# Three stages in one block, a later place for two sines, and a new order and split of the key work

## The edit

The three functions no longer open a block of their own: each returns what its engines do, and one block runs them one after the other. The meetings between them are replaced by waits (`cond_copied` and `cond_moved` behind the projection, `um_copied` ahead of the convolution). VectorE makes the low parts of heads 0, 1 and 2, and head 0's products come in the order in which their parts are made. The functions of the tables move to later heads, the last two sines to heads 11 and 16, and 20 heads instead of 14 are written out ahead of the loop. In the attention, keys are turned ahead of queries with a semaphore of their own, the key blocks are split 3, 2, 3 instead of 4, 2, 2 over VectorE, GpSimd and ScalarE, and GpSimd's `hidden` stands behind its `blocks`. The Toeplitz loads share a semaphore by fours.

```diff
-        project_out(nc, t, m)
-        attend_own(nc, t, m)
+        conditioning = project_out(nc, t, m)
+        own_blocks = attend_own(nc, t, m)
...
-        convolve_and_feed(nc, t, m)
+        feed = convolve_and_feed(nc, t, m)
+        with nc.Block() as block:
...
+            @block.tensor
+            def _(pe):
+                conditioning.tensor(pe)
+                own_blocks.tensor(pe)
+                feed.tensor(pe)
...
# project_out
-    PEELED, PER = 14, 6
+    PEELED, PER = 20, 6
...
     gpsimd:
-            for h in range(2, PEELED):
+        for h in range(RING, PEELED):
                 split(h, h % 2, h % RING)
...
     tensor:
+        def multiply_in_order():
+
+            for weights, o, ready, count in ((wo_high, out_high, high_ready, 2), (wo_high, out_low, out_low_ready, 1), (wo_low, out_high, low_ready, 1)):
+                pe.wait_ge(ready, count)
+                for j in range(KT):
+                    for half in range(HT):
+                        ins = nc.tensor.matmul(bank(m, j * HT + half), exact(weights[:, 0, j * P:(j + 1) * P]),
+                                               exact(o[:, 0, half * 512:(half + 1) * 512]),
+                                               start=weights is wo_high and o is out_high, stop=False)
+            ins.then_inc(head_done, 1)
+
+        multiply_in_order()
+        for h in range(1, PEELED):
+            multiply(h, h % RING, False, False)
...
     vector:
-            for h in range(2):
+        for h in range(RING):
...
     scalar:
             functions = {
-                4: (("half_re", th, half_re, ACT.Tanh), ("mag_b", m.fac_b, mag_b, ACT.Exp), ("mag_a", m.fac_a, mag_a, ACT.Exp)),
-                6: (("sh", sh, arg_s, ACT.Sin), ("ch", ch, arg_c, ACT.Sin)),
-                8: (("ang_b", mag_b, ang_b, ACT.Sin),),
-                9: (("ang_a", mag_a, ang_a, ACT.Sin),),
-                12: (("ang_a2", cnt_a, ang_a, ACT.Sin),),
+            5: (("half_re", th, half_re, ACT.Tanh), ("mag_b", m.fac_b, mag_b, ACT.Exp), ("mag_a", m.fac_a, mag_a, ACT.Exp)),
+            7: (("sh", sh, arg_s, ACT.Sin), ("ch", ch, arg_c, ACT.Sin)),
+            9: (("ang_b", mag_b, ang_b, ACT.Sin),),
+            11: (("ang_a", mag_a, ang_a, ACT.Sin),),
+            16: (("ang_a2", cnt_a, ang_a, ACT.Sin),),
             }
...
-                if h == 1:
+            if h == 3:
                     act.wait_ge(ssm_in, 16 * 7)
                     nc.scalar.activation(dt, log_dt, ACT.Exp).then_inc(gen_s, 1)
                     nc.scalar.activation(a_re, log_a, ACT.Exp).then_inc(gen_s, 1)
# attend_own
-    BLOCKS_V, BLOCKS_P, BLOCKS_A = range(0, 4), range(4, 6), range(6, 8)
+    BLOCKS_V, BLOCKS_P, BLOCKS_A = range(0, 3), range(3, 5), range(5, 8)
...
     gpsimd:
+        pool.wait_ge(m.cond_copied, m.cond_parts)
+        pool.wait_ge(m.cond_moved, m.cond_parts)
...
                 root(tile)
-                hidden(tile + 1)
                 blocks(tile)
+            hidden(tile + 1)
...
     tensor:
-                for c in range(2):
+            for c, done in ((1, k_turned), (0, qk_turned)):
                     for k in range(KT):
                         ins = nc.tensor.transpose(bank(m, TR + c)[:, k * P:(k + 1) * P], norm[:, c, k * P:(k + 1) * P], m.ident)
-                ins.then_inc(qk_turned, 1)
+                ins.then_inc(done, 1)
...
+        pe.wait_ge(m.cond_copied, m.cond_parts)
+        pe.wait_ge(m.cond_moved, m.cond_parts)
             project(0, (0, 1))
...
     vector:
             def scale_keys(tile):
-                dve.wait_ge(qk_turned, tile + 1 + LEAD)
+            dve.wait_ge(k_turned, tile + 1 + LEAD)
# convolve_and_feed
     sync:
+        sp.wait_ge(m.um_copied, TILES + LEAD)
             sp.dma_start(raw, t["w_base"].rearrange("p k n -> p (k n)")).then_inc(weights_in, 16)
...
     tensor:
-                for g in range(BPT):
-                    s = BPT * q + g
-                    pe.wait_ge(m.toep_in[s % TOEP], 16 * (s // TOEP) + 16)
+            pe.wait_ge(m.toep_in[q % (TOEP // BPT)], 16 * BPT * (BPT * q // TOEP + 1))
...
+        pe.wait_ge(m.um_copied, TILES + LEAD)
             for q in range(TILES):
                 products(q)
```

More of the change, by code:

```diff
@@ new lines, in gpsimd, with split @@
+    def gpsimd(pool):
+        pool.dma_start(log_dt, row_of(t["log_dt"], S)).then_inc(ssm_in, 16)
+        for dst, name in ((log_a, "log_a"), (a_im, "a_imag"), (c_re, "c_re"), (c_im, "c_im")):
+            pool.dma_start(dst, t[name]).then_inc(ssm_in, 16)
+        pool.dma_start(tab[:, 0:SA + SB2], t["consts"][:, C_LA:C_LB + SB2]).then_inc(ssm_in, 16)
+        pool.dma_start(quarter, t["consts"][:, C_QTR:C_QTR + 1]).then_inc(ssm_in, 16)
+        def split(h, i, n):
+            pool.wait_ge(high_ready, 2 * h + 1)
+            out_row = out_t[:, bass.ds(h, 1), :].rearrange("p o n -> p (o n)")
+            nc.gpsimd.tensor_tensor(exact(out_low[:, n, :]), out_row, out_high[:, n, :], ALU.subtract)
+            pool.wait_ge(high_ready, 2 * h + 2)
+            if isinstance(h, int) and h == RING:
+                pool.wait_ge(low_ready, RING)
+            nc.gpsimd.tensor_tensor(exact(wo_low[:, n, :]), m.wo_raw[:, i, :], wo_high[:, n, :], ALU.subtract).then_inc(low_ready, 1)
+        for h in range(RING, PEELED):
+            split(h, h % 2, h % RING)
+        with pool.Fori(0, LOOPS) as it:
+            for j in range(PER):
+                split(PER * it + (PEELED + j), (PEELED + j) % 2, (PEELED + j) % RING)
+        pool.wait_ge(ssm_in, 16 * 7)
@@ new lines, in tensor, with multiply @@
+    def tensor(pe):
+        def multiply(h, n, first, last):
+            pe.wait_ge(low_ready, h + 1)
+            for j in range(KT):
+                cols = slice(j * P, (j + 1) * P)
+                for weights, outs in ((wo_high, (out_high, out_low)), (wo_low, (out_high,))):
+                    for o in outs:
+                        for half in range(HT):
+                            ins = nc.tensor.matmul(bank(m, j * HT + half), exact(weights[:, n, cols]),
+                                                   exact(o[:, n, half * 512:(half + 1) * 512]),
+                                                   start=first and weights is wo_high and o is out_high,
+                                                   stop=last and weights is wo_low)
+                if last:
+                    ins.then_inc(cond_summed, 1)
+            if not last:
+                ins.then_inc(head_done, 1)
+        def multiply_in_order():
+            for weights, o, ready, count in ((wo_high, out_high, high_ready, 2), (wo_high, out_low, out_low_ready, 1), (wo_low, out_high, low_ready, 1)):
+                pe.wait_ge(ready, count)
+                for j in range(KT):
+                    for half in range(HT):
+                        ins = nc.tensor.matmul(bank(m, j * HT + half), exact(weights[:, 0, j * P:(j + 1) * P]),
+                                               exact(o[:, 0, half * 512:(half + 1) * 512]),
+                                               start=weights is wo_high and o is out_high, stop=False)
+            ins.then_inc(head_done, 1)
+        multiply_in_order()
+        for h in range(1, PEELED):
+            multiply(h, h % RING, False, False)
+        with pe.Fori(0, LOOPS - 1) as it:
+            for j in range(PER):
+                multiply(PER * it + (PEELED + j), (PEELED + j) % RING, False, False)
+        for h in range(HQ - PER, HQ):
+            multiply(h, h % RING, False, h == HQ - 1)
@@ L1266, in attend_own @@
     m.toep = m.big[:, 0:TOEP * L].rearrange("p (s n) -> p s n", s=TOEP)
-    m.toep_in = [sem(f"toep_in{i}") for i in range(TOEP)]
+    m.toep_in = [sem(f"toep_in{i}") for i in range(TOEP // BPT)]
     m.y_t = region["keys"].rearrange("p (k n) -> p k n", k=KT)
@@ new lines, in attend_own, with sync, store_x @@
+    scope.close()
+    def sync(sp):
+        sp.wait_ge(lag_made, 1)
+        sp.dma_start(m.lag_dram[:, 0:L].rearrange("s (a b) -> a s b", a=SA), lags[0:SA, :].rearrange("p (s b) -> p s b", s=S)).then_inc(lag_out, 16)
+        sp.dma_start(m.lag_dram[:, L:L + P], zero[0:S, :]).then_inc(lag_out, 16)
+        sp.wait_ge(lag_out, 32)
+        def store_x(tile):
+            sp.wait_ge(masked, tile + 1 + LEAD)
+            for b in range(BPT):
+                sp.dma_start(m.x_dram[:, :, :].rearrange("t (g b) n -> (t g) b n", b=B)[:, tile * BPT + b, :], m.x[b * S:(b + 1) * S, tile, :]).then_inc(m.x_stored, 16)
+        for tile in range(TILES - 2):
+            store_x(tile)
+        sp.wait_ge(made, 3 * TILES + LEAD)
+        for i in range(TOEP):
+            toeplitz(sp, m, i, i)
+        for tile in range(TILES - 2, TILES):
+            store_x(tile)
@@ new lines, in gpsimd, with hidden, root, blocks @@
+    def gpsimd(pool):
+        pool.sem_inc(tile_in, LEAD)
+        pool.sem_inc(blocks_p, LEAD)
+        pool.sem_inc(rstd_ready, LEAD)
+        pool.wait_ge(m.cond_copied, m.cond_parts)
+        pool.wait_ge(m.cond_moved, m.cond_parts)
```

(253 more changed lines are left out.)

1039 lines of the change are left out of this document (386 added, 653 removed).

## What the kernel has to compute

```python
x = x + own_attn(paged_attn(x, Wq, Wk, Wv, Wo, ..., k_cache, v_cache, block_table, seqlens),
                 w_qkv, q_ln, k_ln, w_out)
x = x + ffn(ssm(x, length, log_dt, C, log_A_real, A_imag, D), W_base, ..., lora_A, lora_B)

def paged_attn(...):   # 32 sequences of 32 tokens, 32 query heads, 8 key heads, D = 128
    ...
    o = einsum('bhqk,bkhd->bqhd', softmax(scores), v_all).reshape(bsz, seqlen, HQ * D)
    return einsum('bse,de->bsd', o, Wo)              # 4096 -> 512, "the output projection"

def own_attn(h, ...):  # 32 heads of 16, causal in a sequence, ALiBi
    qkv = clip(einsum('bsd,ed->bse', h, w_qkv), -8, 8)
    q, k, v = split(qkv, 3); q = layer_norm(q); k = layer_norm(k)
    probs = softmax(where(causal, q @ k.T * 16**-0.5 + alibi, -inf))
    return einsum('bsd,ed->bse', probs @ v, w_out)

def ssm(u, ...):       # a kernel of 512 lags for each of 32 channels, then a masked convolution
    dtA = (-exp(log_A_real) + 1j * A_imag) * exp(log_dt)
    K = 2 * einsum('hn,hnl->hl', C * (exp(dtA) - 1) / A, exp(dtA * lags)).real
    return (causal_conv(u * mask, K) + u * mask * D) * mask

def ffn(x, ...):       # x @ W_base.T + b + sparsemax-routed LoRA experts
```

## Where the time went without the edit

| | before |
|---|---|
| median of three runs | 1412.34 us |
| profiled execution, its time / its span | 1409.65 us / 1407.8 us |
| TensorE busy (share of the span) | 1356.7 us (96%) |
| VectorE, ScalarE, GpSimd busy | 954.0, 823.5, 881.4 us |
| first and last product of the output projection | 971.40 us; ends at 1154.6 us |
| head 0's products end; one further head takes | 978.7 us; 5.44 us |
| granted clock of TensorE, 1045 to 1050 and 1050 to 1055 us | 0.64 and 0.68 |
| the same, 1030 to 1045 and 1055 to 1085 us | 1.00 |
| own-block attention, one tile | 20.0 us |

### Profiler output for the unedited kernel

One profiled execution on the slowest core, in us unless ns is written; L12 is line 12 of the kernel. 1 busy time (PEld: TensorE's weight loads), 2 busy tenths in 40 slices (PEclk: granted clock), 3 DMA queues, 4 the chain that ended last, 5 costly groups with the idle time before them and its releaser, 6 DMA issues. The chain is left out here.

```text
span 1407.8 us, 30712 instructions
## 1 busy us (share of the span) xinstructions
PE 1356.7 (96%) x8343; PEld 1097.2 (78%) x8343; DVE 954.0 (68%) x2564; ACT 823.5 (58%) x2130; POOL 881.4 (63%) x1219
## 2 busy tenths in 40 slices
PE   7999999999999999999999999998989998999998
PEld 6778888878888888888888888886868875666656
DVE  4688888877777767776767776776970017888627
ACT  4588999986666666666666666654423234555332
POOL 1186776797887878787878787874766642122021
PEclk9999999999999999999999999999999999999999
DMA  7543343357888888887888888882111150000362
GB/s 231 144 148 113 112 142 112 112 155 227 242 247 239 255 240 254 241 255 239 248 244 245 245 248 246 245 249 59 53 38 50 47 209 3 15 15 15 128 240 60
DMA packets 221659, 232.61 MB, mean 165 GB/s; under 512 B 30160, under 2 KB 178800, under 8 KB 219824
## 3 DMA queue, kind: packets, MB, share of 16 engines
q1 hardware_dynamic: 183376, 122.62, 29.7%
q0 software_dynamic: 38240, 109.47, 25.7%
HBM read 202.53 MB, written 29.44 MB: 165 GB/s over the span
## 5 line engine op out<-in xcount | busy, mean ns | idle before, releaser
L275 POOL DMA_INDIRECT gathered_values<-in_v,idx_now x256 | 260.7, 1018 | 109.8 <-issue 56.4
L917 DVE CUSTOM_DVE_ANT_0 wk<-psum,wk 128x544 f32<-128x544 f32 x256 | 185.5, 724 | 164.8 <-PE psum L760 153.9
L939 ACT ACTIVATE wk<-psum 128x512 f32<-128x512 f32 x256 | 152.8, 597 | 223.3 <-PE psum L831 223.3
L845 PE MATMUL psum<-wk,gathered_values 128*128 128x128 f32 x2048 | 270.8, 275 | 1.3 <-ACT wk L939 1.3
L845 PEld LDWEIGHTS psum<-wk,gathered_values 128*128 128x128 f32 x2048 | 248.9, 192 | 1.8 <-ACT wk L939 1.7
L442 POOL TENSOR_SCALAR roped<-raw,wk 128x128 f32<-128x128 f32 x320 | 184.8, 594 | 104.1 <-DVE raw L624 103.7
L772 ACT ACTIVATE wk<-wk,small 128x544 f32<-128x544 f32 x256 | 191.7, 749 | 27.5 <-DVE small L921 4.4
L759 PE MATMUL psum<-gathered_keys,qb 128*128 128x288 f32 x512 | 169.2, 412 | 3.5 <-DMA gathered_keys<-k_dram 2.7
L655 PE MATMUL psum<-w_high,x_high 128*128 128x512 f32 x384 | 157.8, 411 | 8.7 <-DVE w_low L565 8.7
L831 PE MATMUL psum<-ident,wk 128*128 128x128 f32 x1024 | 154.6, 274 | 0.4 <-DVE wk L897 0.3
L760 PE MATMUL psum<-gathered_keys,qb 128*128 128x256 f32 x512 | 152.3, 379 | 0.0
(11 more groups left out here) (260 smaller groups left out, 2550.5 us busy)
## 6 DMA issues: line engine op xcount, KB each, us to landing
gathered_keys<-in_kT SPq DMA_DIRECT2D x776, 64.0 KB
q_dram<-stage_q SPq DMA_DIRECT2D x64, 256.0 KB, 2.3
qb<-q_dram POOLq DMA_DIRECT2D x64, 256.0 KB, 3.2
gathered_keys<-in_kT POOLq DMA_DIRECT2D x248, 64.0 KB
gathered_values<-in_w SPq DMA_DIRECT2D x11, 1024.0 KB, 5.5
wo_raw<-in_wo SPq DMA_DIRECT2D x32, 256.0 KB, 2.7
big<-lag_dram SPq DMA_DIRECT2D x32, 256.0 KB, 6.4
v_dram<-stage_v SPq DMA_DIRECT2D x64, 64.0 KB, 2.0
```

The lines of the kernel that those rows point to most:

```text
L275: pool.indirect_dma_start(out=value_block(m, half, k), out_offset=None, in_=t["v"].rearrange("a g k n -> (a g k) n"), in_offset=bass.Indir ...
L845: ins = nc.tensor.matmul(out_bank(j // HALF)[:, r * P:(r + 1) * P], value_block(m, slot, k)[:, r * D:(r + 1) * D], probs_t[:, j % 2, k * P ...
L917: nc.vector.tensor_tensor_reduce(out=masked[:, j % 2, :], in0=scores_bank(j), in1=mask[:, j // HK, :], scale=1.0, scalar=-3.0e38, op0=ALU. ...
L939: nc.scalar.activation(probs_t[:, j % 2, :], turned_bank(), ACT.Copy).then_inc(p_copied, 1)
```

## Measured

Run time went down by 0.8%.

The changed kernel takes 1399.81 us (median of five, 1398.39 to 1404.73) against 1412.34 us (five runs too, 1411.51 to 1413.0). The medians differ by 12.5 us; the ratio over all runs is 0.992, 95% interval 0.9908 to 0.9933, which is 9.5 to 13.0 us less. The forecast was 1396.0 us.

The account below looks back on a forecast made before the run. Each stage was taken as bound by TensorE, so its standstills count. Savings of 7.3 + 1.3 + 3.5 + 4.8 = 16.9 us gave 1395.4, taken as 1396.0 us for losses at the seams; range 1391 to 1402.

Parts of the forecast that it names:

- The stall with its slow clock: Output projection: TensorE's 5.0 us wait for wo_low and the slow clock after it, 7.3 us, all goes.
- The finer steps: Projection: VectorE slower beside unpaused GpSimd, last angle near 1057 us, head 17 ready some 2 us before TensorE wants it.
- The earlier start: Start of the projection: head 0 begins when its high halves exist, near 970.1 instead of 971.40 us; 1.3 us.
- The tiles: Attention: keys turned first and one key block fewer on VectorE save 3.9 us over seven tiles, 0.9 in the first.
- the allowance of 0.15 us: Attention tiles: GpSimd's state copies behind its blocks may hold VectorE's mask back, so 0.55 us counted instead of 0.7.
- The joins: Two joins, 2.58 and 2.32 us of idle TensorE: 1.9 saved at the first, 1.6 at the second, 3.5 together.

## Looking back

### Why the prediction was right, and where it missed

The kernel became faster (1412.34 to 1399.81 us) mainly because the last sine of the state-space tables no longer stops the output projection. ScalarE used to wait 13.57 us for an angle from VectorE ahead of that sine, then had three heads' high parts to catch up, and TensorE stood 5.0 us for one low part and ran at a granted clock of 0.64 to 0.68 for a while. With only the sine moved, from behind head 12 to behind head 16, the kernel before went from 1413.17 to 1405.96 us (ratio 0.9945, 7.8 us). With the sine alone put back into the changed kernel, TensorE waited 6.48 us and 6.6 us of the gain were lost. The traces show the loss without the scatter of the totals: from the end of head 0's products to the last product, heads 1 to 31 took 175.85 us before and 168.60 after, 168.60 with the sine alone moved, and 176.98 with it alone put back.

**The stall with its slow clock, forecast at 7.3 us: right.** Heads 1 to 31 lost 7.25 us before (175.85 against 168.60) and nothing after. The finer steps held too. VectorE was slower under an unbroken GpSimd: from its first table operation to the last angle it took 76.2 us instead of 67.6. ScalarE still waited 5.89 us, and head 17's low part came 2.7 us before TensorE wanted it (1066.6 against 1069.3), where about 2 had been forecast. Behind head 16 was late enough, with little to spare.

**The earlier start, forecast at 1.3 us: right.** TensorE's first product of the projection now starts 1.63 instead of 2.97 us behind ScalarE's first copy, and head 0's products end 9.0 instead of 10.3 us behind it. That the second figure fits as well is partly luck: both profiles ran head 0 at a low clock for a while, and in three of the later kernels with this start, at a granted clock of 1.00, head 0 ended at 7.4 us. Stall and start together were 8.6 us in the forecast, and the stage's products end 8.5 us earlier from that copy (186.16 to 177.62).

**The tiles, forecast at 3.9 us for seven and 0.9 for the first: wrong, nearly all of it.** The forecast gave keys first and one block less on VectorE 0.7 us a tile, and took off 0.15 for GpSimd's state copies (it copies the next tile's states and splits them into a high and a low part), which now stand behind its blocks. The first half held: scores wait 0.19 instead of 0.81 us for key blocks. The step that failed was the allowance of 0.15 us. The copies coincide with VectorE's mask, which then takes 1.82 instead of 0.75 us, and TensorE waits 0.76 us more to turn the masked rows. Six periods between scores took 119.65 us before and 119.99 after: 0.06 us a tile lost, instead of 0.55 gained. With the copies alone put back ahead of the blocks the mask took 0.75 us again and six periods took 117.30 us, so the copies behind the blocks cost 0.45 us a tile; the kernel ran at a ratio of 0.9883 instead of 0.992. Even then the gain was 0.39 us a tile and not 0.7, mainly because the copies ahead slow VectorE's key blocks: three took 2.60 us, where four had taken 2.71 before and three take 2.16 with the copies behind.

The mask reads two operands from SBUF (the key positions and the row). In one tile of the changed kernel GpSimd's subtraction starts at the same time, 1292.28 us, and ends after 1.28 us at 1293.56; the mask ends at 1294.10, half a microsecond later. With the subtraction out of its way it took 0.75 us. The Trainium skill says under "SBUF: two separate sides" on the page SBUF — State Buffer that VectorE, in an operation with two SBUF inputs, and GpSimd, in one that reads SBUF, exclude each other from a shared port pair for a whole instruction. By that rule the mask would stand still until the subtraction ends and take 1.28 + 0.75 = 2.03 us; the trace agrees in the main, with 1.82.

In the first tile the wait ahead of the scores fell by 0.36 us only (2.80 to 2.44), since VectorE was copying the lag table (1165.31 to 1166.99 us) before it could take the keys, and the turn of the first tile began 0.3 us later behind the attention's first product (13.52 against 13.20). From the first to the eighth scores the two profiles differ by 0.5 us (141.24 and 140.77), but the kernel with the sine alone moved, whose attention is that of before, took 140.65: this 0.5 us is scatter.

**The joins, forecast at 3.5 us: right in size, but not kept.** TensorE's idle time ahead of the attention fell from 2.58 to 0.99 us and ahead of the convolution from 2.32 to 0.69: 3.2 us. The forecast took for granted that the convolution would then run as before. It did not: TensorE waited 1.6 us for the first masked rows, which need the sequence lengths, and 1.0 us for a Toeplitz load. The loads of the lengths still stood behind the last stores of the attention in SyncE's queue, and the Toeplitz loads behind them. With three blocks again the kernel ran at a ratio of 0.9922, no different from 0.992, and the stretch from the convolution's first product to the first routing product took 23.6 us instead of 25.0. With the lengths alone loaded early, in one block, both waits were gone and that stretch took 22.2 us, against 24.3 to 25.0 in the three kernels with one block and the lengths late; the ratio was 0.9893. (Against the kernel before, the stretch had grown by 1.1 us only, because that one's first 64 products there had run at a low clock, 6.20 instead of 4.51 us.) So one block gives its two joins in full only together with that load.

The sum of 16.9 us thus came to 11.1 in the traces, counted behind the unchanged paged attention, and to 11.3 by the ratio. The difference is the tile term (4.8 forecast, 0.5 in the traces and that scatter) and the convolution's waits. The range of 1391 to 1402 us held because the stall, the one large term, was read well; that the convolution's first 64 products ran 1.7 us faster than in the profile before, over the same instructions, was luck, and it hid most of the new waits there.

### What to carry to other kernels

Before an engine's work is moved to where it no longer delays its own consumer, look at what the other engines do at that time: GpSimd's copies cost 0.45 us a tile more behind its blocks than ahead of them, because VectorE's mask ran there. They were not free ahead of them either. When a join is removed, follow the loads that the next stage needs first: part of TensorE's early start is returned at once if a small load still stands behind the old stage's stores. A function on a shared in-order engine is best placed where its input is ready, and how far it may wait is the slack of the ring behind it: here a wait of 5.89 us was free and one of 13.57 was not.

### What the runs showed of the hardware

The same idle time did not always cost the same clock. The convolution's first 64 products took 6.20 us before the change and 4.51 us in each of the six later kernels, two of which had an idle time of 2.2 and 2.3 us ahead of them, as the kernel before had. At the start of the projection the granted clock was 0.61 and 0.53 from 976 to 980 us in the changed kernel and 1.00 in the one with the copies put back, over the same instructions; that stage was 1.6 us longer for it (178.61 against 177.00). The first scores took 3.40 us in the one and 1.93 in the other. Differences of 1.5 us in one stage between two single profiles can be no more than this, and only the periods inside the loop, which repeat to 0.2 us in six (119.87, 119.99, 120.00 and 120.06 us in four kernels with the same loop), tell smaller ones apart here.

VectorE's small operations were slowed by GpSimd too. In the projection of the kernel before, operations on 128 x 32 elements take 0.19 us while GpSimd stands still and up to 2.4 us beside its subtractions, as here on the timeline:

```profile
1020.37 0.18 DVE L1153 TENSOR_SCALAR wk<-wk 128x32 f32<-128x32 f32 x1
1020.59 2.41 DVE L1154 TENSOR_TENSOR wk<-wk 128x32 f32<-128x32 f32 x1
```

GpSimd's subtraction for a low part ran from 1020.55 to 1022.95 us. This is a large part of why the last angle came late: the same chain of VectorE's table operations, up to that angle, took 63.7 us with the sine put back behind head 12, where ScalarE's stop leaves GpSimd idle for 13.54 us, and 76.2 us in the changed kernel, where GpSimd works on. Whether the chain itself can be shortened was not tried.
